# Flow attention: destination rows by one-hot products instead of gathers, padded small products, source sums loaded from two queues

**Profiler page.** The page is one execution under the profiler, slowest core; times in us unless marked ns, Lnnn a source line. Parts: engine busy times, 40 slices in busy tenths (PEclk is TensorE's granted clock), DMA queues, the critical chain, the costliest instruction groups (busy, mean ns, idle before and its releaser), DMA issues. The chain is left out here.

```text
span 7102.7 us, 147656 instructions
## 1 busy us (share of the span) xinstructions
PE 5454.9 (77%) x38609; PEld 4092.5 (58%) x38609; DVE 5123.9 (72%) x18612; ACT 2137.1 (30%) x5581; POOL 4039.4 (57%) x4120
## 2 busy tenths in 40 slices
PE   3999998455555577777776398699999999999664
PEld 2777777244444445666664144476666666666553
DVE  4888888455555525777775698588888888888676
ACT  1000000200000001000000176377777777777100
POOL 1777776077777704777773000477777777777100
PEclk7999999666656666999998655799999999999898
DMA  1333333022222201222221100344444444444343
GB/s 52 88 87 89 86 89 78 13 63 64 63 63 63 62 1 45 66 66 66 66 66 31 54 1 1 91 131 131 130 129 131 129 130 130 129 131 126 108 139 91
DMA packets 355214, 582.57 MB, mean 82 GB/s; under 512 B 100443, under 2 KB 197144, under 8 KB 355042
## 3 DMA queue, kind: packets, MB, share of 16 engines
q0 software_dynamic: 183040, 362.91, 18.0%
q1 hardware_dynamic: 172130, 219.18, 10.8%
HBM read 510.18 MB, written 71.52 MB: 82 GB/s over the span
## 5 line engine op out<-in xcount | busy, mean ns | idle before, releaser
L556 POOL DMA_INDIRECT e_rows<-table_dram,e_idx x1632 | 1592.4, 976 | 546.1 <-issue 512.3
L1997 PE MATMUL bank<-x_w,x_hid 128*128 128x128 f32 x6528 | 953.4, 289 | 5.8 <-ACT x_hid L2046 5.8
L769 POOL DMA_INDIRECT e_rows<-table_dram,e_idx x816 | 814.8, 999 | 248.4 <-issue 246.9
L1946 POOL DMA_INDIRECT message_rows_dram<-x_row,x_pidx x816 | 803.1, 984 | 266.3 <-issue 245.9
L1938 POOL DMA_INDIRECT x_y<-flow_table_dram,x_idx x816 | 784.3, 961 | 270.1 <-issue 198.9
L1997 PEld LDWEIGHTS bank<-x_w,x_hid 128*128 128x128 f32 x6528 | 797.0, 192 | 104.6 <-ACT x_hid L2046 6.2
L812 PE MATMUL bank<-e_rows,e_hot 128*128 128x160 f32 x1632 | 440.0, 440 | 504.5 <-DMA e_rows<-table_dram,e_idx 254.7
L626 PE MATMUL bank<-e_hot,e_prod_v 128*96 128x96 f32 x4896 | 782.5, 269 | 0.0
L621 PE MATMUL bank<-e_hot,e_prod_s 128*128 128x128 f32 x3264 | 712.5, 301 | 72.3 <-DVE l_acc_x L689 47.2
L576 ACT ACTIVATE e_hid<-bank 128x256 f32<-128x256 f32 x408 | 156.8, 384 | 1930.4 <-PE bank L599 1920.6
L668 DVE TENSOR_TENSOR e_prod_s<-bank,e_rows 128x128 f32<-128x128 f32 x1632 | 461.5, 283 | 354.9 <-DMA e_rows<-table_dram,e_idx 354.2
(11 more groups left out here) (381 smaller groups left out, 10118.7 us busy)
## 6 DMA issues: line engine op xcount, KB each, us to landing
a_row<-message_rows_dram SPq DMA_DIRECT2D x204, 264.0 KB, 2.7
x_ea<-in_attr64T SPq DMA_DIRECT2D x408, 128.0 KB
x_scaled<-attn_rows_dram SPq DMA_DIRECT2D x408, 128.0 KB
e_rows<-table_dram,e_idx POOLq DMA_INDIRECT x2448, 2.5
e_attr<-in_attr64T SPq DMA_DIRECT2D x408, 64.0 KB
x_y<-flow_table_dram,x_idx POOLq DMA_INDIRECT x816
message_rows_dram<-x_row,x_pidx POOLq DMA_INDIRECT x816
e_attr<-in_attr8T SPq DMA_DIRECT2D x408, 8.0 KB
```

The lines of the kernel that those rows point to most:

```text
L556: nc.gpsimd.indirect_dma_start(rows[:, k.h4, j, :], None, t.table, bass.IndirectOffsetOnAxis(ap=idx[:, k.h4, j:j + 1], axis=0)).then_inc(r ...
L769: nc.gpsimd.indirect_dma_start(rows[:, k.h4, j, :], None, t.table, bass.IndirectOffsetOnAxis(ap=idx[:, k.h4, j:j + 1], axis=0)).then_inc(r ...
L1946: nc.gpsimd.indirect_dma_start(a.rows, bass.IndirectOffsetOnAxis(ap=pidx[:, k.h2, j:j + 1], axis=0), row[:, k.h2, j, :], None).then_inc(se ...
L1997: nc.tensor.matmul(o[:, s * O:(s + 1) * O], hid[:, s, c, e], w2[:, s, c, :], start=(j % 2 == 0 and s == 0 and c == 0), stop=False, skip_gr ...
```

**Old kernel.**

| stretch of the span, us | what runs | PE busy | DVE busy | ACT busy | POOL busy | granted PE clock |
|---|---|---|---|---|---|---|
| 4100 to 4400 (three slices of 100) | logits | 98.8, 98.8, 98.9 | 90.1, 90.1, 90.1 | 75.9, 75.6, 75.8 | 0 | 0.50 |
| 4900 to 5500 | messages | 591.52 | 495.84 | 429.76 | 456.82 | 1.00 |
| 6700 to 6900 | flow_sums | 132.69 | 152.03 | 0 | 0 | 0.91 |

**Computes.**

```python
xn = x[:, :128]
logits = leaky_relu(concatenate([xn[col], xn[row]], -1) @ w_att + b_att, 0.01)
flow_in = concatenate([xn[col], edge_attr], -1)            # 128 + 64 values
def direction(mask, w1, b1, g1, be1, w2, b2, g2, be2):
    attn = masked_softmax(logits, mask[:, None])            # over all edges
    h = attn * flow_in
    h = relu(layernorm(h @ w1 + b1) * g1 + be1)             # 256 values
    h = relu(layernorm(h @ w2 + b2) * g2 + be2)             # 128 values
    return segment_sum(where(mask[:, None], h, 0.0), row, num_segments=n)
flow_total = concatenate([direction(row > col, ...t2d), direction(row < col, ...d2t)], 1)
```

**Modification.**

- `edge_masks` also stores the masks and the destinations as f32 rows, and writes the source number, the direction and "no direction" into one value (`source + 0`, `+ KEY`, `+ 2 KEY`).
- `logits` spreads only the destinations on TensorE; the sources' row is loaded into all 128 partitions by a broadcast transfer.
- `messages` has no gathers. The 32 table rows from the group's first destination on are loaded for both directions, with the two biases as rows 64 and 65 (`window`). VectorE makes one-hots of the destinations times the attention (`hots`), and a f32 product of 66 rows adds the table rows and the bias on TensorE. VectorE then copies the sum. The bias and gain products get 128 rows, the rest zero. The whole loop stands in a further loop over passes (further 32-node spans), one for these inputs; edges outside the pass are sent to dump rows.
- `flow_sums` loads each group in two halves from the queues of SyncE and ScalarE. ScalarE makes the difference to the span's start, and VectorE makes one compare over both directions at once.

```diff
                 sp.dma_start(a.mask_rows[s].rearrange("(i e) -> i e", i=IT2), maskB[:, s, :]).then_inc(s_out, 16)
-            sp.wait_ge(s_out, 64)
+                sp.dma_start(a.mask_rows_f[s].rearrange("(i e) -> i e", i=IT2), maskF[:, s, :]).then_inc(s_out, 16)
+            sp.dma_start(a.dst_rows_f[0].rearrange("(i e) -> i e", i=IT2), rowsF[:, 1, :]).then_inc(s_out, 16)
+            sp.wait_ge(s_out, 112)
...
             link(tt(a.meta[:, :, 1], f[:, :, 0], f[:, :, 1], ALU.is_lt))
             link(tt(a.meta[:, :, 2], f[:, :, 0], f[:, :, 1], ALU.is_gt))
-            link(ts(idxf[:], a.meta[:, :, 2], float(NP), None, ALU.mult))
-            link(tt(idxf[:], idxf[:], f[:, :, 1], ALU.add))
-            link(nc.vector.tensor_copy(a.yidx[:], idxf[:]))
+            stt = nc.vector.scalar_tensor_tensor
+            link(stt(out=a.meta[:, :, 0], in0=a.meta[:, :, 1], scalar=-2.0 * KEY, in1=f[:, :, 0], op0=ALU.mult,
+                     op1=ALU.add))
+            link(stt(out=a.meta[:, :, 0], in0=a.meta[:, :, 2], scalar=-1.0 * KEY, in1=a.meta[:, :, 0], op0=ALU.mult,
+                     op1=ALU.add))
+            link(ts(a.meta[:, :, 0], a.meta[:, :, 0], 2.0 * KEY, None, ALU.add))
             link(nc.vector.tensor_copy(rowsF[:], rowsI[:]))
             link(ts(low[:], rowsI[:], 127, None, ALU.bitwise_and))
             link(nc.vector.tensor_copy(lowB[:], low[:]))
-            link(tt(maskB[:, 0, :], rowsF[:, 0, :], rowsF[:, 1, :], ALU.is_lt))
-            tt(maskB[:, 1, :], rowsF[:, 0, :], rowsF[:, 1, :], ALU.is_gt).then_inc(s_rows, 1)
+            tt(maskF[:, 0, :], rowsF[:, 0, :], rowsF[:, 1, :], ALU.is_lt)
+            link(tt(maskF[:, 1, :], rowsF[:, 0, :], rowsF[:, 1, :], ALU.is_gt))
+            nc.vector.tensor_copy(maskB[:], maskF[:]).then_inc(s_rows, 1)
...
                 k = at(0)
                 sp.wait_ge(S["spread"], k.back4)
-                for s in range(2):
-                    sp.dma_start(row[:, k.h4, s, :], a.low_rows[s:s + 1, k.span(GE)]).then_inc(row_in[k.h4], 16)
+                sp.wait_ge(S["hot_src"], k.back4)
+                sp.sem_inc(S["loads"], 1)
+                sp.dma_start(row[:, k.h4, :], a.low_rows[1:2, k.span(GE)]).then_inc(row_in[k.h4], 16)
+                sp.dma_start(wide[:, k.h4, :], a.low_rows[0:1, k.span(GE)].broadcast_to([P, GE])).then_inc(
+                    wide_in[k.h4], 16)
             run(sp, step)
...
             def spread_rows(k):
-                pe.wait_ge(row_in[k.h4], k.landed(2))
-                pe.wait_ge(S["hot_src"], k.back2)
+                pe.wait_ge(row_in[k.h4], k.landed(1))
                 pe.wait_ge(S["distance"], k.back2)
-                for s in range(2):
-                    last = nc.tensor.matmul(spread[k.h2][s][:, :], ones[:], row[:, k.h4, s, :], start=True,
-                                            stop=True)
-                last.then_inc(S["spread"], 1)
+                nc.tensor.matmul(spread[k.h2][:, :], ones[:], row[:, k.h4, :], start=True, stop=True).then_inc(
+                    S["spread"], 1)
...
             def low_hots(k):
-                dve.wait_ge(S["spread"], k.done)
+                dve.wait_ge(wide_in[k.h4], k.landed(1))
                 dve.wait_ge(S["picked"], k.back2)
-                nc.vector.tensor_scalar(hot[:, k.h2, 0, :], spread[k.h2][0][:, :], a.iotaP[:, 0:1], None,
+                nc.vector.tensor_scalar(hot[:, k.h2, 0, :], wide[:, k.h4, :], a.iotaP[:, 0:1], None,
                                         ALU.is_equal).then_inc(S["hot_src"], 1)
...
-        idx, pidx = sb("idx", [P, 4, TG], I32), sb("pidx", [P, 2, TG], I32)
+        pidx = sb("pidx", [P, 2, TG], I32)
+        window = sb("window", [66, 4, H])
+        hots = sb("hots", [66, 4, GE])
+        dst_wide, attn_wide = sb("dst_wide", [64, 4, GE]), sb("attn_wide", [64, 4, GE])
+        node = sb("node", [64, NG])
+        own = sb("own", [64, 1])
+        win = sb("win", [1, NG], I32)
+        rel = sb("rel", [P, ET])
+        valid, away = sb("valid", [P, ET]), sb("away", [P, ET])
+        dump = sb("dump", [P, 1])
+        places = sb("places", [P, ET], I32)
         ea, scaled = sb("ea", [P, 4, GE]), sb("scaled", [P, 4, GE])
-        mask = sb("mask", [6, 4, GE], BF16)
-        y = sb("y", [P, 4, TG, H])
+        mask = sb("mask", [P, 4, GE], BF16)
         z = sb("z", [P, 2, TG, H])
         st1, mv1 = sb("st1", [P, 2, TG, 6]), sb("mv1", [P, 2, TG, 2])
...
+        for s, n in enumerate(("d2t", "t2d")):
+            for h in range(4):
+                loads.append((window[64 + s:65 + s, h, :], ins[f"L3_gnn_{n}_b1"].rearrange("(a n) -> a n", a=1)))
...
+                sp.dma_start(node[:], t.base_dram.rearrange("(a g) -> a g", a=1).broadcast_to([64, NG])).then_inc(
+                    s_node, 16)
...
+                link(nc.vector.memset(ones[:], 0.0))
+                link(nc.vector.memset(ones[0:3, :], 1.0))
+                nc.vector.memset(mask[:], 0.0)
+                nc.vector.memset(vecs[:], 0.0)
+                nc.vector.memset(vecs2[:], 0.0).then_inc(s_split, 1)
                 link(nc.vector.memset(eps[:], EPS))
                 for r, sp_ in ((raw, split), (raw2, split2)):
...
+                link(nc.vector.tensor_copy(own[:], a.iotaP[0:64, :]))
+                link(nc.vector.tensor_scalar(own[WIN:2 * WIN, :], own[WIN:2 * WIN, :], -1.0 * WIN, None, ALU.add))
+                dve.wait_ge(s_node, 16)
+                link(nc.vector.tensor_scalar(node[:], node[:], own[:, 0:1], None, ALU.add))
+                link(nc.vector.tensor_copy(win[:], t.win0[:]))
+                link(nc.vector.tensor_copy(rel[:], t.dstrel[:]))
+                link(nc.vector.tensor_scalar(dump[:], a.iotaP[:], float(EP), None, ALU.add))
+                link(nc.vector.tensor_copy(away[:], a.pos[:]))
+                link(nc.vector.tensor_scalar(away[:], away[:], dump[:, 0:1], None, ALU.subtract))
         block = ctx.enter_context(nc.Block())
         z_ps = [core.bank[0], core.bank[1]]
         t_ps = [core.bank[2], core.bank[3]]
...
+        def passes(eng, step, ahead=0, behind=0):
+            count = eng.value_load(t.passes[0:1, 0:1], min_val=1, max_val=NBIN)
+            with eng.Fori(0, count) as p:
+                run(eng, step, ahead, behind, base=eng.snap(p * IT))
+            return count
...
+                    begin = sp.value_load(win[0:1, v.span(1)], min_val=0, max_val=NP - WIN)
...
                         sp.dma_start(ea[half_rows, v.h4, :], ins["attr64T"][:, v.span(GE)]).then_inc(in_[v.h4], 16)
                         sp.dma_start(scaled[half_rows, v.h4, :], a.attn_rows[s:s + 1, v.span(GE)].broadcast_to(
                             [64, GE])).then_inc(in_[v.h4], 16)
+                        own_rows = slice(WIN * s, WIN * s + WIN)
+                        sp.dma_start(attn_wide[own_rows, v.h4, :], a.attn_rows[s:s + 1, v.span(GE)].broadcast_to(
+                            [WIN, GE])).then_inc(in_[v.h4], 16)
+                        sp.dma_start(window[own_rows, v.h4, :], tables[s, ds(begin, WIN), :]).then_inc(in_[v.h4], 16)
                     if m:
                         sp.dma_start(mask[3 * s:3 * s + 3, m.h4, :], a.mask_rows[s:s + 1, m.span(GE)].broadcast_to(
                             [3, GE])).then_inc(mask_in[m.h4], 16)
-            run(sp, step, ahead=1)
+                if v:
+                    sp.dma_start(dst_wide[:, v.h4, :], a.dst_rows_f[0:1, v.span(GE)].broadcast_to([64, GE])).then_inc(
+                        in_[v.h4], 16)
+                    sp.dma_start(hots[64:66, v.h4, :], a.mask_rows_f[:, v.span(GE)]).then_inc(in_[v.h4], 16)
+            count = sp.value_load(t.passes[0:1, 0:1], min_val=1, max_val=NBIN)
+            with sp.Fori(0, count) as p:
+                sp.wait_ge(S["pass"], p + 1)
...
-            def gather(k):
-                pool.wait_ge(S["indices"], k.done)
-                pool.sem_inc(S["turns"], 1)
-                for j in range(TG):
-                    nc.gpsimd.indirect_dma_start(y[:, k.h4, j, :], None, a.table, bass.IndirectOffsetOnAxis(
-                        ap=idx[:, k.h4, j:j + 1], axis=0)).then_inc(rows_in[k.h4], 16)
...
                     scatter(at(-3))
-            run(pool, step, ahead=2, behind=3)
...
             def first_product(k):
                 pe.wait_ge(S["scaled"], k.done)
-                pe.wait_ge(mask_in[k.h4], k.landed(2))
+                pe.wait_ge(S["hots"], k.done)
+                pe.wait_ge(in_[k.h4], k.landed(10))
                 pe.wait_ge(S["z_copied"], k.prev)
                 for j in range(TG):
                     o = z_ps[j // 2][:, H * (j % 2):H * (j % 2) + H]
                     e = slice(j * P, (j + 1) * P)
                     nc.tensor.matmul(o, scaled[:, k.h4, e], w1b[:], start=True, stop=False)
-                    last = nc.tensor.matmul(o, mask[:, k.h4, e], vecs[:, 0:H], start=False, stop=True)
+                    last = nc.tensor.matmul(o, hots[:, k.h4, e], window[:, k.h4, :], start=False, stop=True)
```

(154 more changed lines are left out.)

38 lines of the change are left out of this document (20 added, 18 removed).

**Predicted.** TensorE was taken to bound messages and logits, VectorE the source sums. 7120 us less 180 (messages), 115 (sums) and 85 (logits), plus 20 around the loops, gave 6760 us, between 6610 and 6910.

**Outcome.** The edit cost 2.9% of the run time.

The changed kernel takes 7335.43 us (median of 4 runs, 7320.24 to 7343.05), the kernel before 7124.28 us: a ratio of 1.0294, 95% interval 1.0272 to 1.0316. It is slower. The profiled execution has a span of 7341.3 us, 238.6 more than before.

A forecast was written before the change was run, and what follows sets the result against it.

The forecast's parts named there:

- Source sums: Source sums loop: VectorE sets the 1.87 us step; compare and subtraction leave it, giving some 1.3 us, 115 us less.
- Two queues as a help: Source sums loads: two queues and four buffers allow some 1.3 us per group.
- Messages: Messages stage: padding saves 0.2 us per bias product, first product breaks even; 9.3 us per group, 180 us less.
- Logits: Logits stage: TensorE sets 2.0 us; one of two spread products leaves, about 0.4 us of issue, 85 us less.
- Around the loops: Before the loops: masks, stores and placing add some 20 us.
- The way to a slower end that was named: Messages: padding removes no gap, f32 product adds 260 us, loads starve the loop; about 7200 us; slower given 0.04.

**Why the prediction was wrong.**

The change was forecast to save 360 us, and it cost 211 (7335.43 against 7124.28 us). The main cause is the order of waits in the new loop of the source sums, which took 880 us instead of 397. The compare there took 0.692 us as forecast; the step that failed is the overlap, which was assumed and not followed through the code.

- **Source sums, forecast 1.3 us per group instead of 1.87: wrong, 4.3 us.** The forecast took two operations out of VectorE's step and said that two queues and four buffers allow 1.3 us. No row showed that figure, and the waits that come with moving the difference and half of the loads to ScalarE were put at nothing. But ScalarE was given both the load of a later group, which waits for sums just made, and the difference that VectorE's compare needs, in that order; and VectorE does the compare ahead of the addition that releases the next products. In the trace one group runs products 2.05 us, load issued 0.18 us later, difference 0.73 us after that issue, compare, addition, products again: 4.24 us with nothing beside it. With the addition merely put ahead of the compare, the whole kernel fell from 7335.43 to 6896.46 us. With the whole stage put back, it took 6846.28 us. The kernel before also had a compare ahead of that addition, but for a group one step nearer, and its loads were SyncE's alone; by its code the circle through its loads covered four groups. The Trainium skill, in "PSUM — Partial Sum Buffer", section "Engine vs sequencer instructions", states that the queues of ScalarE and VectorE are strictly first in, first out; the trace agrees, as the difference, whose data are there, starts only after the load ahead of it (6806.80 after 6806.07 us).

- **The clock was not in the forecast of the sums.** With the waits TensorE's granted clock in the loop was 0.50, which is 1.2 GHz, instead of 0.91, and eight passes took 2.05 us instead of 1.13. With products on zeros put into the wait the clock was 1.00, and the loop still took 704 us. With only the addition put first, the clock was 0.77. So the low clock is a consequence of the waits and adds 176 us; the waits alone cost 307.

- **Two queues as a help: wrong.** A half of 132 KB landed 2.6 us (SyncE's queue) and 3.0 us (ScalarE's) after its issue, the whole load of 264 KB in the kernel before after 2.7 us. With the addition put first in both, halves from two queues gave 448 us for the loop, and one whole load from SyncE's queue 332 us (6776.16 us in all). The second also takes the load out of ScalarE's order; what each of the two is worth was not separated. The Trainium skill, in "DMA: Bandwidth & Descriptors", section "Rules for kernel authors", advises one transfer of 128 partitions over two of disjoint halves; the traces agree in that a half took about as long to land as the whole. The forecast's 1.3 us was also too low for the loop with both orders mended: 1.63 us were measured.

- **Messages, forecast 9.3 us per group, 180 us less: right in kind, somewhat small.** The stage went from 2106.8 to 1875.3 us, 9.2 us per group. The bias product with the passes ahead of it fell from 1.29 to 1.00 us with the padding to 128 rows, 0.29 us instead of the 0.2 forecast. The full f32 window product in place of the six-row one left the first product at 0.87 us against 0.84, about even, as forecast. TensorE is busy 98% of the stage now and VectorE 94%, so little time is left on either. The Trainium skill, "TensorEngine Tiling (Array Packing)", section "Key Properties", states that a change of tiling mode drains TensorE. The 0.29 us per product would fit that, but no run here shows that a product of few rows is such a change, and none took the padding alone.

- **Logits, forecast 85 us less: 60.** The spread product left as said, and the step fell from 1.74 to 1.45 us. The forecast took 2.0 us as the step of before, where the stage gives 1.74 (355.3 us for 204 groups), and looked at TensorE alone. ScalarE's two operations (0.69 and 0.63 us), busy 267.5 of 295.4 us, are the next limit.

- **Around the loops, forecast 20 us more: some 20.** A further 27 us of the profiled difference lie in layers that the change does not touch.

- **The way to a slower end that was named did not happen.** It was a full f32 product on top of unchanged gaps, with starved loads in messages, to about 7200 us; messages became faster. (Its sum also kept the gains of the sums and the logits, which it called eaten.) The slower end came from the stage that was counted as a sure gain.

The terms other than the sums come out together: with the old source sums the kernel took 276 us less than the kernel before, where messages, logits and the stages between them had been forecast at -245. In part that is luck, as messages gave 52 us more than forecast and logits 25 us less.

**What to carry to other kernels.**

When work moves to another engine, write down for each engine the order of its waits and follow one group through all of them until it comes back; the length of that circle, divided by the number of groups that it spans, is a floor for the step, whatever the busy times say. Here a circle of some 4.3 us over one group gave 4.3 us per group, and one of 4.4 us over two groups 2.2. Do not put a load that waits for a buffer ahead of an operation that the next group needs, on an engine that works in order; let an engine without other work issue it. On the engine that adds results, put the operation that frees the next product ahead of the one that prepares a later group.

**What the runs showed of the hardware.**

- In the loop of the source sums ScalarE's next operation started 0.73 us after its load was issued (1.03 us in one group of four), and with both halves on SyncE its two loads followed each other 0.66 us apart: issuing these transfers took time on the engine that did it.
- A load of 132 KB and one of 264 KB took nearly the same time from issue to landing: 2.6 to 3.0 us and 2.7 to 2.9 us.
- With waits of some 2.2 us between its products TensorE stood at a granted clock of 0.50 through the 880 us of the loop. With products on zeros in the same waits the clock was 1.00.
